# Rotary products of q and k summed on GpSimd before their transposes, rotation tables scaled in chunks during the projection

## What was changed

GpSimd's loop gets `rotate`, which adds `tc` to `ts` in place once both products are there, behind the scaling of the probabilities of the same step; `transposes` then takes only the sum, with 8 plain transposes where there were 16 accumulating ones. GpSimd's cos product (`front`) no longer waits for the transposes of the tile before it but for the sum. The scaling of the tables leaves the loop: it is done in four chunks of four tiles each, between the stagings of the last eight tiles of the projection, and the waits on the tables become a wait for all of them. The constant AHEAD goes.

```diff
@@ -395,37 +394,44 @@
 
 
 
-                def scale_tables(t):
-                    row = bass.ds(t, 1)
-                    cos, sin = (scaled[:, c, :, row, :].rearrange("p s o d -> p s (o d)") for c in range(2))
-                    g.tensor_tensor(cos, cos, qkscale[:, l], ALU.mult).then_inc(s_scaled, 1)
+                def scale_cos(j):
+                    rows = slice(4 * j, 4 * j + 4)
+                    cos = scaled[:, 0, :, rows, :]
+                    g.tensor_tensor(cos, cos, qkscale[:, l, :, None, :].to_broadcast([P, 2, 4, DH]), ALU.mult).then_inc(s_scaled, 1)
+
+                def scale_sin(j):
+                    rows = slice(4 * j, 4 * j + 4)
                     for h in range(2):
                         o, i = slice(32 * h, 32 * h + 32), slice(32 * (1 - h), 32 * (1 - h) + 32)
-                        g.tensor_tensor(sin[:, :, o], sin[:, :, o], qkscale[:, l, :, i], ALU.mult).then_inc(s_scaled, 1)
-                stage_h(0, 0)
-                stage_h(1, 1)
-                stage_h(2, 0)
-                stage_h(3, 1)
-                tiles_in_pairs(pool, 4, 4, TILES - 4, TILES - 4, stage_h)
+                        sin = scaled[:, 1, :, rows, o]
+                        g.tensor_tensor(sin, sin, qkscale[:, l, :, None, i].to_broadcast([P, 2, 4, 32]), ALU.mult).then_inc(s_scaled, 1)
+                for t in range(8):
+                    stage_h(t, t % 2)
                 pool.wait_ge(s_tab, 64 * (l + 1))
-                for t in range(4):
-                    stage_h(TILES - 4 + t, t % 2)
-                    if t < 3:
-                        scale_tables(t)
+                for j in range(GROUPS):
+                    stage_h(8 + 2 * j, 0)
+                    scale_cos(j)
+                    stage_h(9 + 2 * j, 1)
+                    scale_sin(j)
 
 
 
                 def front(t, T):
-                    pool.wait_ge(s_scaled, 3 * T + 3)
+                    pool.wait_ge(s_scaled, 3 * GROUPS * (l + 1))
                     pool.wait_ge(s_qn, T + 1)
-                    after(pool, s_tt, 2 * T)
+                    after(pool, s_qr, T)
                     g.tensor_tensor(tc.rearrange("p (s h) d -> p s h d", s=2), qn.rearrange("p (s h) d -> p s h d", s=2),
                                     scaled[:, 0, :, bass.ds(t, 1), :].to_broadcast([P, 2, HEADS, DH]),
                                     ALU.mult).then_inc(s_tc, 1)
 
+                def rotate(t, T, u):
+                    pool.wait_ge(s_tc, T + 1)
+                    pool.wait_ge(s_ts, 2 * T + 2)
+                    g.tensor_tensor(ts[u], tc, ts[u], ALU.add).then_inc(s_qr, 1)
+
                 for t in range(2):
                     front(t, TILES * l + t)
-                    scale_tables(t + 3)
+                    rotate(t, TILES * l + t, t)
 
                 def step(t, u):
                     T = TILES * l + t
@@ -436,9 +442,9 @@
                         after(pool, s_pt, 2 * T)
                         g.tensor_tensor(pr.rearrange("p (b k) -> p b k", b=8), sc[u].rearrange("p (b k) -> p b k", b=8),
                                         sinv[:, :, None].to_broadcast([P, 8, P]), ALU.mult).then_inc(s_pn, 1)
-                        if not (isinstance(t, int) and t + AHEAD >= TILES):
-                            scale_tables(t + AHEAD)
-                tiles_in_pairs(pool, 0, 2, TILES - AHEAD - 1, TILES, step)
+                    if not (isinstance(t, int) and t + 2 >= TILES):
+                        rotate(t + 2, T + 2, u)
+                tiles_in_pairs(pool, 0, 2, TILES - 2, TILES, step)
 
                 if l + 1 < DEPTH:
                     split_wqkv(l + 1)
@@ -607,16 +613,14 @@
 
 
                 def transposes(t, T, u):
-                    pe.wait_ge(s_ts, 2 * T + 2)
-                    pe.wait_ge(s_tc, T + 1)
+                    pe.wait_ge(s_qr, T + 1)
                     after(pe, s_qev, T)
                     after(pe, s_xb, 2 * (T - 3))
-                    cos, sin = (z.rearrange("p h d -> p (h d)") for z in (tc, ts[u]))
+                    both = ts[u].rearrange("p h d -> p (h d)")
                     for s, bank in ((1, 0), (0, 1)):
                         for g in range(PAIRS):
                             c = INNER * s + P * g
-                            mm(ps[:, bank, P * g:P * (g + 1)], cos[:, c:c + P], ident[:], is_transpose=True, start=True, stop=False)
-                            ins = mm(ps[:, bank, P * g:P * (g + 1)], sin[:, c:c + P], ident[:], is_transpose=True, start=False, stop=True)
+                            ins = tr(ps[:, bank, P * g:P * (g + 1)], both[:, c:c + P], ident[:])
                         ins.then_inc(s_tt, 1)
 
                 def scores(t, T, u):
@@ -1111,7 +1115,7 @@
                                     ALU.mult).then_inc(s_qn, 1)
 
                 def times_sin(t, T, u):
-                    dve.wait_ge(s_scaled, 3 * T + 3)
+                    dve.wait_ge(s_scaled, 3 * GROUPS * (l + 1))
                     dve.wait_ge(s_qn, T + 1)
                     after(dve, s_tt, 2 * (T - 1))
                     qh, th = (z.rearrange("p (s h) d -> p s h d", s=2) for z in (qn, ts[u]))
```

More of the change, by code:

```diff
@@ L29 @@
 GROUPS = N // GROUP
-AHEAD = 5
 NEG = -3.0e38
@@ L155, in build @@
         s_nm, s_nq, s_nr = sem("norm_clipped"), sem("norm_rooted"), sem("norm_inverted")
-        s_qn, s_tc, s_ts = sem("qk_normed"), sem("times_cos"), sem("times_sin")
+        s_qn, s_tc, s_ts, s_qr = sem("qk_normed"), sem("times_cos"), sem("times_sin"), sem("qk_rotated")
         s_tt, s_kev, s_qev = sem("qk_transposed"), sem("kt_saved"), sem("qt_saved")
```

## The computation

```python
qkv = shift_token(x) @ wqkv            # 128 -> 3 * 512
q, k, v = heads of qkv                 # 8 heads of 64
q = l2norm(q) * qs                     # qs, ksc: one scale per column of a head
k = l2norm(k) * ksc
q = q * cos * scale + rotate_half(q) * sin * scale
k = k * cos / scale + rotate_half(k) * sin / scale
sim = (8 * q) @ k.T                    # each window of 64 against itself and the one before
attn = softmax(where(mask, -max, sim))
x = x + (attn @ v) @ wo
```

## Where the time went without the edit

| what | value |
|---|---|
| time, median of 3 runs | 609.26 us (605.27 to 611.41) |
| the profiled execution: time, span | 610.9 us, 608.8 us |
| busy over the span: PE, DVE, ACT, POOL | 86%, 75%, 59%, 44% |
| window 230 to 320 us (attention loop, layer 0): PE, DVE, ACT, POOL busy | 87.34, 76.48, 64.10, 60.01 of 90 us |
| granted clock in that window | 1.00 |
| window 440 to 530 us (attention loop, layer 1): PE, DVE, ACT, POOL busy | 88.27, 83.55, 63.91, 63.22 of 90 us |

### One profiled run, no edit

The page is one execution under the profiler, slowest core; times in us unless marked ns, Lnnn a source line. Parts: engine busy times, 40 slices in busy tenths (PEclk is TensorE's granted clock), DMA queues, the critical chain, the costliest instruction groups (busy, mean ns, idle before and its releaser), DMA issues.

```text
span 608.8 us, 11303 instructions
## 1 busy us (share of the span) xinstructions
PE 521.9 (86%) x3351; PEld 446.5 (73%) x3381; DVE 456.9 (75%) x726; ACT 360.7 (59%) x1001; POOL 267.5 (44%) x271
## 2 busy tenths in 40 slices
PE   6699999988967899999995979956999999986852
PEld 3467788876757899999973657756999999964541
DVE  1544554466999899999745678995999999626697
ACT  2324343335975777777766539947776666766431
POOL 7721100000155877786542201355888775332340
PEclk9869999996997999999997989987999999996986
DMA  8400000008333122222280002330222222200002
GB/s 291 102 1 2 0 1 1 2 1 172 138 122 95 36 70 69 69 69 69 69 167 7 1 1 104 122 112 1 71 69 69 69 68 66 66 10 0 1 1 69
DMA packets 42154, 37.28 MB, mean 61 GB/s; under 512 B 21987, under 2 KB 28429, under 8 KB 42125
## 3 DMA queue, kind: packets, MB, share of 16 engines
q1 hardware_dynamic: 42124, 36.92, 21.0%
HBM read 27.47 MB, written 9.44 MB: 61 GB/s over the span
## 4 chain that ended last, share of the span: by engine, by line
PE 32%; DVE 17%; ACT 9%; issue 7%; DVEq 1%; POOL 1%; POOLq 0%; ACTq 0%
PE ps L639 6%; ACT big L848 5%; PE ps L659 5%; DVE big L1120 5%; PE ps L667 4%; PE ps L720 2%; PE ps L722 2%; PE ps L721 2%; DVE smax L1127 2%; DVE ot L1141 2%; DVE gu_lo L1204 2%; PE ps L601 2%; PE ps L600 2%; PE ps L602 2%; PE ps L619 1%
## 5 line engine op out<-in xcount | busy, mean ns | idle before, releaser
L848 ACT ACTIVATE big<-ps,smax 128x128 f32<-128x128 f32 x256 | 90.1, 377 | 66.7 <-DVE smax L1127 66.6
L422 POOL TENSOR_TENSOR big<-big,scaled 128x1024 f32<-128x1024 f32 x32 | 76.7, 2398 | 37.9 <-PE ps L619 20.1
L437 POOL TENSOR_TENSOR big<-big,sinv 128x1024 f32<-128x1024 f32 x32 | 60.7, 1896 | 50.6 <-DVE sinv L1133 43.8
L639 PE MATMUL ps<-kring,qbd 128*128 128x128 f32 x512 | 71.5, 285 | 11.2 <-ACT qbd L837 9.8
L639 PEld LDWEIGHTS ps<-kring,qbd 128*128 128x128 f32 x512 | 68.1, 200 | 15.7 <-issue 11.1
L618 PE MATMUL ps<-ident,big 128*128 128x128 f32 x256 | 61.7, 285 | 9.9 <-DVE big L1120 9.4
L848 ACT ACTIVATION_READ_ACCUMULATOR big<-ps,smax 128x1 f32 x256 | 55.2, 216 | 0.0
L1120 DVE TENSOR_TENSOR big<-big,scaled 128x512 f32<-128x512 f32 x32 | 53.1, 1700 | 0.6
L1141 DVE COPY ot<-ps 64x512 f32<-64x512 f32 x64 | 43.9, 686 | 10.9 <-PE ps L659 9.9
L1127 DVE TENSOR_REDUCE smax<-ps 128x4 f32<-128x512 f32 x64 | 41.8, 686 | 12.1 <-PE ps L639 11.4
L659 PE MATMUL ps<-big,vs 128*128 128x128 f32 x256 | 49.5, 275 | 0.0
(11 more groups left out here) (162 smaller groups left out, 1412.4 us busy)
## 6 DMA issues: line engine op xcount, KB each, us to landing
v_dram<-v_tmp SPq DMA_DIRECT2D x32, 256.0 KB, 2.0
vs<-v_dram SPq DMA_DIRECT2D x32, 256.0 KB, 2.8
vm<-v_dram SPq DMA_DIRECT2D x62, 128.0 KB, 2.9
scaled<-in_xpos SPq DMA_DIRECT2D x8, 512.0 KB, 7.1
qk_all<-in_rope SPq DMA_DIRECT2D x4, 512.0 KB, 8.1
wqkv<-in_w_qkv SPq DMA_DIRECT2D x2, 768.0 KB, 7.4
scaled<-in_x SPq DMA_DIRECT2D x4, 256.0 KB, 5.2
out<-qk_all SPq DMA_DIRECT2D x4, 256.0 KB, 2.3
```

What stands on the lines that cost most here:

```text
L422: g.tensor_tensor(tc.rearrange("p (s h) d -> p s h d", s=2), qn.rearrange("p (s h) d -> p s h d", s=2), scaled[:, 0, :, bass.ds(t, 1), :]. ...
L437: g.tensor_tensor(pr.rearrange("p (b k) -> p b k", b=8), sc[u].rearrange("p (b k) -> p b k", b=8), sinv[:, :, None].to_broadcast([P, 8, P] ...
L639: ins = mm(ps[:, 2 + b, c:c + P], qbd[:, g, w].rearrange("p h q -> p (h q)"), keys[:, g], start=False, stop=True, skip_group_check=True)
L848: act_fn(sc[u][:, P * c:P * (c + 1)], ps[:, 2 + c // 4, P * (c % 4):P * (c % 4 + 1)], ACT.Exp, bias=smax[:, c:c + 1], accum_out=ssum[:, c: ...
```

## Timing with the edit

Run time went up by 6.5%.

The changed kernel takes 648.42 us (median of 4 runs, 646.96 to 650.50) against 610.0 us (median of 4 runs) for the kernel before: a ratio of 1.0647, with a 95% interval of 1.0579 to 1.0715. The profiled execution took 647.3 us, with a span of 645.5 us.

The account below looks back on a forecast made before the run. The prediction took a ring of mutually exclusive GpSimd and VectorE SBUF work to bound the loop: 8.9 us plus reciprocal and handovers, 9.3 us per tile, 1.6 more than before; 609 + 46 = 655 us, range 636 to 671.

Parts of the forecast that it names:

- Its mechanism: Attention loop: GpSimd and VectorE exclude each other in two-input operations on SBUF, so the added sum lengthens each tile by 1.6 us.
- TensorE's relief: Attention loop: eight of sixteen q and k transposes go, giving TensorE 0.88 us per tile; period could fall to about 6.9 us.
- the exclusive work: Per tile, cos product 2.36, probabilities 1.90, sum 2.3, normalisation 1.2 and sin products 1.15 cannot overlap: together 8.9 us.
- the allowance on top of it: Per tile, 0.2 us for the reciprocal and some handovers on top of 8.9 us; 9.3 us expected.
- the time of a tile before in layer 1: Attention loop of the kernel before: one tile takes 7.73 us, applied to the steady tiles of both layers.
- The ring: Attention loop: probabilities, sum, next tile's normalisation, cos product, sin products, reciprocal, next probabilities form a closed chain; 9.3 us expected.
- The cost of the sum: GpSimd's new sum of 1024 elements costs about 2.3 us, from 3448 ns for a plain subtraction of 1536 elements.
- 28 steady tiles and 1 us per layer for the start: Both layers: some 28 steady tiles add 44 us; the first sum ahead of the first transposes adds about 1 us per layer.
- The table scaling in chunks: During the projection: the chunks fit into GpSimd's idle time there and save little.
- The way to the other side: Attention loop: partial exclusion or overlapped sum lets TensorE gain 0.5 us over 28 tiles, about 595 us; over 1% faster 0.05.

## Afterwards

### Why the prediction was right

The prediction was 655 us with a range of 636 to 671; 648.4 was measured. Its mechanism is the one that the runs show. Several of its sizes were off, each by a few tenths of a microsecond per tile: TensorE's relief, the exclusive work, the allowance on top of it, and the time of a tile before in layer 1.

**The main cause.** GpSimd and VectorE do not work at the same time when GpSimd reads SBUF and VectorE has two inputs there, and the sum put 2.35 us more of such work per tile into a loop that had no room for it. Clearing buffers for about 2.0 us in the sum's place, which reads nothing, gave 615.7 us; the sum gave 648.4. Of the 648.4 - 615.7 = 32.7 us between them some 9.5 are put down to the clears being shorter than the sum (an estimate: 0.43 us per tile in layer 0, 0.25 in layer 1, 14 tiles each); the rest, about 23 us, is the price of reading SBUF in that place. A copy of 128x1024 on GpSimd took 1.04 us alone and 2.04 us when issued 0.08 us behind the normalisation. The sum itself took 2.35 us undisturbed and 3.40 us behind the normalisation. The prediction had this for two-input operations of both engines; the copy shows that on GpSimd's side one input from SBUF is enough. The Trainium skill, SBUF — State Buffer, section "Who interferes with whom", states that a VectorE instruction with two SBUF inputs contends with a GpSimd instruction that reads SBUF, and not with one that only writes it. The traces here agree on both halves: copies and additions collide, a clear of 1.81 us lay over a whole normalisation and neither was longer.

**That TensorE set the pace before, and eight transposes less would be worth something: right, but smaller than the 0.88 us per tile.** With the sum left out altogether the kernel took 592.8 us, 16.5 us less than the kernel before beside it, and a tile 7.16 us instead of 7.73. The prediction had said about 6.9 us. The ring, a closed chain of operations in which each waits for the one before, of cos product, sin products, reciprocal, probabilities and normalisation is then the limit: in one tile of layer 0 GpSimd waited 1.35 us for the normalisation and 1.42 us for the reciprocal. That the gain comes from TensorE's eight transposes alone is not shown, as the cos product was also free to start earlier in that run.

**The cost of the sum, about 2.3 us from the plain subtraction of the weights (3448 ns for 1536 elements): right.** It took 2.35 us where nothing held it up.

**The sum of exclusive work, 8.9 us: 0.3 us too large.** With the sum moved ahead of the probabilities GpSimd is idle for only 0.63 us of a tile, while VectorE finishes the sin products, and the tile takes 8.58 us. The prediction added whole recorded durations, but operations hold each other up for a little less than these: a normalisation, 1.23 us where nothing holds it up, lengthened the probabilities by 2.88 - 1.90 = 0.98 us and the sum by 3.40 - 2.35 = 1.05.

**The allowance for the reciprocal and handovers, 0.4 us on top: right in kind, 0.2 us too large in the mean.** The changed kernel needs 9.09 us per tile, 9.3 was said. Its tiles of layer 0 alternate: one takes 9.33 us, as the prediction's ring has it, the next 8.85, because there one of the two sin products runs between the sum and the cos product. That the order of work has a part in this is shown by moving the sum ahead of the probabilities, nothing else: 634.3 us, 14 us less, and 8.58 us per tile. In that order GpSimd is idle 0.63 us per tile instead of 1.92, as the reciprocal and its handover lie beside the sum.

**TensorE's clock, which the prediction left out.** In the changed kernel TensorE idles about 2.8 us in every other tile of layer 0, and behind some of these waits its clock falls: over two tiles the granted clock was 0.91, eight transposes took 1.91 us instead of 1.04, and VectorE then waited 1.29 us for the output projection. But two other tiles, with the granted clock at 1.00, took the same 18.18 us, so that there the slower clock cost nothing; from the third tile on, all tiles of layer 0 took 8.85 or 9.33 to 9.35 us in turn, whatever the clock. One tile of layer 1 took 9.90 us, with a wait of 2.20 us for the output projection, where its neighbours took 9.0. The Trainium skill, TensorE: Matmul & The Clock Gate, section "What's actually happening", gives 1.2 GHz as the level of a TensorE that has been idle and 2.4 GHz of a busy one. The transposes at nearly twice their time behind the idle stretch agree with it; behind another idle stretch of 2.76 us they took 1.04 us, so not every such stretch brings the lower level.

**28 steady tiles and 1 us per layer for the start.** The two loops grew by 19.3 and 15.9 us from first to last probabilities, 35.2 us, where 28 x 1.6 = 44 had been set. Per tile the growth was less than the 1.6 us of the prediction: over the first 13 periods of each loop it was 17.6 / 13 = 1.35 us in layer 0 and 14.8 / 13 = 1.14 us in layer 1, where a tile had taken 7.99 us on average before (the first one 10.13) and not the 7.73 that the prediction took for both layers. Layer 0 started no later, and the stretch before the probabilities of layer 1 grew by 3.7 us. The time after the second loop was 2.0 us shorter, and why is open.

**The table scaling in chunks changes nothing: right.** Alone it gave 609.1 us, a ratio of 1.0004 (0.9966 to 1.0042), though it takes 14 us of GpSimd's work out of a window of 90 us. That work lay in GpSimd's gaps while TensorE set the pace.

**The way to the other side (the exclusion is only partial, or the sum lies over reductions and PSUM copies) did not occur.** The reductions and the copy out of PSUM do overlap with GpSimd freely (two reductions took 1.29 us beside the probabilities, which kept their 1.90), but they fill only part of a tile; with 6.6 us of GpSimd's reading and 2 us of VectorE's two-input work per tile, something must wait.

### What to carry to other kernels

Before work is moved to GpSimd, add up per period what GpSimd reads from SBUF and what VectorE does with two SBUF inputs: here 1.90 + 2.36 + 2.35 and 2.0 to 2.4 us, which is more than the 7.7 us that TensorE needed. This sum, and not either engine's busy share, was close to the bound here (8.6 to 9.0 us, with 8.58 and 9.09 measured in the two orders), and GpSimd at 44% of the span was no sign of room for 2.35 us more. If such a sum must stay, its place in the in-order queue matters too: moved ahead of the probabilities, which wait for VectorE's reciprocal, it cost 14 us less.

### What the runs showed of the hardware

A GpSimd operation of two elements is held up as long as a large one: 1.25 us instead of 0.20 behind a normalisation of 1.23 us. An experiment that is to be free of this contention may not read a single element from SBUF on GpSimd. And a VectorE addition with one operand in PSUM (the residual, 0.61 us for two) leaves GpSimd alone: all 32 scalings of probabilities took between 1894 and 1897 ns in the changed kernel, though the addition ran beside most of them. Last, a wait of TensorE of 2.8 us was followed by the lower clock in some tiles and not in others, and in the loop's first layer the period was the same either way.
